# Recurrence and attention on eight cores: the priority tables that order each engine's work are replaced by larger ones

### What does this kernel compute?

```python
# layer 0: three steps of a GRU over aggregated messages
A = (adj != 0).astype(x.dtype)
h = x
for i in range(3):
    m = jnp.einsum('bnd,de->bne', h, weight[i])
    aggr = jnp.einsum('bst,bsd->btd', A, m)
    gi = aggr @ w_ih.T + b_ih
    gh = h @ w_hh.T + b_hh
    r = sigmoid(i_r + h_r); z = sigmoid(i_z + h_z)
    n = tanh(i_n + r * h_n)
    h = (1.0 - z) * n + z * h
x = layernorm(x + h)

# layer 1: 8 heads; layers 2 and 3 are the same with one head
h = x @ proj_kernel + proj_bias
logit = leaky_relu((h @ a1)[:, :, None] + (h @ a2)[:, None, :], 0.2)
attn = softmax(where(G == 1, logit, NEG_INF), axis=2)   # layer 2: axis=1
x = layernorm(x + attn @ h)                             # layer 2: elu(attn @ h)
```

### Which lines change?

The table `LEAN` had one number for each attention item and layer, for all engines alike, and the first layer's number also stood for the layer norm that ends the recurrence (`norm0`, `apply0`). It now has four entries for each item (the layer norm, and layers 1 to 3), and in each entry one number for TensorE and one for the other engines. The part `more0`, which had no number, takes that of the layer norm. The table `PAIR_LEAN` had one number for each pair; `SLOT_LEAN` has one for each of the 24 slots, for all engines alike. All the numbers are new. The names `gates_r`, `gates_z` and `pre` in the new tuple belong to no task of this kernel. The tasks, what each waits for, the modelled durations, the tiles and the instructions of each task stay as they are; the orders of the engines and the number and places of the fills are worked out anew from the new numbers.

```diff
-LEAN = [[1513265, 4656678, 173881], [16253, -13034, 2244641], [-1367378, 2152529, 2588646], [-1797917, 882177, 36488], [607023, -1428411, -2147343], [629068, -2124745, 1911906], [3590359, 1646090, -778489], [-673060, 2050164, 367366], [-669447, 1013920, 369190]]
-PAIR_LEAN = [1245610, -3436, 1408674, -2018956, -2771778, 1233468, 1088886, -1244905]
+LEAN = [
+    [(0, -963449), (36435, 348515), (-2501220, -726055), (-739604, -838443)],
+    [(0, 312646), (18616, -334320), (-2073507, -122668), (275609, -2129690)],
+    [(0, -329976), (-535320, -223568), (361, -629648), (247380, 322326)],
+    [(0, -1170267), (-6867, -733284), (-89152, 275830), (-789321, 500907)],
+    [(0, -1176414), (23171, -2674840), (-2190358, -1069770), (-2554747, -2302099)],
+    [(0, -2961747), (-447245, -2500490), (-2965880, -202221), (-729578, -2192986)],
+    [(0, 343614), (-15645, -1085494), (-2185094, -494242), (-687411, -712772)],
+    [(0, -2549493), (-2882273, 175534), (-119202, 286864), (456396, 368457)],
+    [(0, -2272180), (-125548, 250400), (-556792, -307753), (81492, -860221)],
+]
+SLOT_LEAN = [261886, -113433, -311979, -625116, -982257, -984510, -1074313, -16669, -196919, -319649, -2533808, 267121, 425745, -1073255, -2503466, -2154327, -47121, -845711, -2212801, -255664, -532907, -368818, -2148403, -2496523]
+SLOT_TASKS = ("agg", "gates_h", "gates_u", "gates_r", "gates_z", "gates_rz", "gates_hn", "pre", "gru", "split", "turn")
...
-def leaning(part):
+def leaning(engine, part):
 
     what, *arg = part
     if what == "att":
         q, j = arg[0], arg[1]
-        return LEAN[q][CONTENT[ITEMS[q][2]][j][0] - 1]
-    if what in ("norm0", "apply0"):
-        return LEAN[arg[0]][0]
-    if what in ("agg", "gates_h", "gates_u", "gates_rz", "gates_hn", "gru", "split", "turn"):
-        return PAIR_LEAN[SLOTS[arg[0]][0]]
+        return LEAN[q][CONTENT[ITEMS[q][2]][j][0]][engine != "pe"]
+    if what in ("norm0", "apply0", "more0"):
+        return LEAN[arg[0]][0][1]
+    if what in SLOT_TASKS:
+        return SLOT_LEAN[arg[0]]
     return 0
...
-    urgency = {t: level[t] + leaning(t[1]) for t in T}
+    urgency = {t: level[t] + leaning(*t) for t in T}
```

### What did one profiled run look like?

The page is one execution under the profiler, slowest core; times in us unless marked ns, Lnnn a source line. Parts: engine busy times, 40 slices in busy tenths (PEclk is TensorE's granted clock), DMA queues, the critical chain, the costliest instruction groups (busy, mean ns, idle before and its releaser), DMA issues.

```text
span 415.0 us, 10091 instructions; the slowest of 8 cores (412.4 to 415.0 us)
## 1 busy us (share of the span) xinstructions
PE 404.0 (97%) x3708; PEld 381.9 (92%) x3708; DVE 264.8 (64%) x676; ACT 274.8 (66%) x792; POOL 178.3 (43%) x425
## 2 busy tenths in 40 slices
PE   7999999999999999999999999999999999999993
PEld 6999999999999999999999999999999998889992
DVE  3776434765665667686646766774576567758873
ACT  2354424346788856757768866458775969999783
POOL 1052315233428244835524444651554413616665
PEclk9999999999999999999999999999999999999997
DMA  6830000110100000220000000000000000000002
GB/s 182 261 130 2 2 0 2 39 27 12 55 2 1 2 2 21 62 67 9 2 25 2 2 2 0 27 2 2 2 0 28 2 0 2 3 2 2 3 2 101
DMA packets 6815, 11.26 MB, mean 27 GB/s; under 512 B 880, under 2 KB 2288, under 8 KB 6768
## 3 DMA queue, kind: packets, MB, share of 16 engines
q1 hardware_dynamic: 6768, 10.63, 8.3%
HBM read 8.53 MB, written 2.10 MB: 26 GB/s over the span
## 4 chain that ended last, share of the span: by engine, by line
PE 94%; DVE 2%; DMA 2%; issue 1%; SPq 0%; POOL 0%; POOLq 0%; ACT 0%; DVEq 0%
PE gates_rz L789 11%; PE gates_rz L791 11%; PE gates_rz L790 11%; PE gates_ih L789 6%; PE gates_ih L790 5%; PE gates_ih L791 5%; PE node_bank L865 5%; PE node_bank L847 5%; PE att_bank L807 5%; PE att_bank L1002 3%; PE att_bank L1027 3%; PE att_bank L789 3%; PE att_bank L791 2%; PE att_bank L790 2%; PE node_bank L917 2%; PE att_bank L949 2%
## 5 line engine op out<-in xcount | busy, mean ns | idle before, releaser
L709 POOL TENSOR_TENSOR hn<-h_feat,tr 128x256 f32<-128x256 f32 x48 | 36.1, 752 | 70.9 <-ACT tr L1078 70.5
L789 PE MATMUL gates_rz<-h_hi,whh_hi 128*128 128x256 f32 x192 | 57.6, 300 | 0.5 <-issue 0.5
L789 PE MATMUL gates_rz<-u_hi,wc_hi 128*128 128x256 f32 x192 | 56.6, 295 | 0.0
L791 PE MATMUL gates_rz<-u_hi,wc_lo 128*128 128x256 f32 x192 | 53.7, 279 | 0.0
L791 PE MATMUL gates_rz<-h_hi,whh_lo 128*128 128x256 f32 x192 | 53.6, 279 | 0.0
L790 PE MATMUL gates_rz<-u_lo,wc_hi 128*128 128x256 f32 x192 | 53.6, 279 | 0.0
L790 PE MATMUL gates_rz<-h_lo,whh_hi 128*128 128x256 f32 x192 | 53.6, 279 | 0.0
L1107 ACT ACTIVATE prob<-prob,mtop 128x128 f32<-128x128 f32 x128 | 49.6, 392 | 2.8 <-DVE mtop L1317 2.7
L1251 DVE SCALAR_TENSOR_TENSOR hn<-tr,hn 128x256 f32<-128x256 f32 x48 | 22.8, 476 | 40.3 <-ACT hn L1073 40.2
L1067 ACT ACTIVATE tr<-gates_rz,half_b 128x256 f32<-128x256 f32 x48 | 22.7, 473 | 36.2 <-PE gates_rz L791 35.0
L789 PEld LDWEIGHTS gates_rz<-h_hi,whh_hi 128*128 128x128 f32 x192 | 36.2, 188 | 1.6 <-issue 1.6
(11 more groups left out here) (243 smaller groups left out, 1329.9 us busy)
## 6 DMA issues: line engine op xcount, KB each, us to landing
h_feat<-in_xT SPq DMA_DIRECT2D x8, 256.0 KB, 4.5
x_in<-in_x SPq DMA_DIRECT2D x8, 256.0 KB, 5.6
out<-result SPq DMA_DIRECT2D x7, 256.0 KB, 2.0
adj_in<-in_adj SPq DMA_DIRECT2D x8, 128.0 KB, 5.8
y<-in_wT SPq DMA_DIRECT2D x2, 256.0 KB, 5.6
xn<-in_wih SPq DMA_DIRECT2D x2, 256.0 KB, 5.0
y<-in_whh SPq DMA_DIRECT2D x2, 256.0 KB, 7.0
below<-in_wih SPq DMA_DIRECT2D x1, 256.0 KB, 3.9
```

The source lines that it names most:

```text
L709: pool.tensor_tensor(dd[c][:], h_feat[r][:, c, :], nn[c][:], ALU.subtract).then_inc(d_ready[c], 1)
L789: pe.matmul(o, w_hi, x_hi, start=start, stop=False, skip_group_check=True)
L791: return pe.matmul(o, w_lo, x_hi, start=False, stop=stop, skip_group_check=True)
```

### What were the times without the change?

| | |
|---|---|
| time, median of 3 runs | 416.23 us (416.06 to 416.8) |
| span of the profiled execution | 415.0 us on the slowest core (412.4 to 415.0) |
| TensorE busy | 404.0 us, 97% of the span |
| TensorE weight loads busy | 381.9 us, 92% |
| VectorE busy | 264.8 us, 64% |
| ScalarE busy | 274.8 us, 66% |
| GpSimd busy | 178.3 us, 43% |
| TensorE share of the chain that ended last | 94% |
| mean granted TensorE clock, all cores | 0.994 to 0.998 |

### Did it help?

The edit hardly moved the run time (-0.41%).

The changed kernel takes 414.71 us (median, 414.58 to 415.32) where the kernel before, timed beside it, takes 416.8 us. The ratio is 0.9959 with a 95% interval of 0.9946 to 0.9971: faster by 0.41%, 1.7 us of 416.2. The medians lie 2.1 us apart, but the medians here count executions in a slower state too (one of seven of the kernel before, 436.45 us), which the ratios leave out. The forecast was faster, by 3.6 us. The direction came true and the size did not: by the ratio the gain is just under half of what was forecast.

What follows compares the result with a forecast made beforehand. The prediction took TensorE to bound the kernel, with part of its busy time being fills. A fifth of 18.1 us of fills turned into work gave 3.6 us, so 416.2 - 3.6 = 412.6 us, range 406.5 to 418.5 us.

Steps and rivals of the forecast that it cites:

- Step 1: Whole kernel: TensorE bounds it, busy for 318.98 of 320 us in the recurrence and 56.44 of 57 us after.
- Step 2: From 350 us on: 324 fills, 18.1 us, are the room; a fifth turns into work, 3.6 us.
- Step 3: Last recurrence slot: attention moved behind it brings it earlier; each microsecond moved brings the end nearer by about one.
- Step 4: From TensorE's last product to the end: the last item's layer norm and store, 8.0 us, stay.
- strongest way to the other side: Slot 23 loses to attention work, last slot ends 3 us later, more fills follow: 419.2 us; slower by over 0.2%: 0.27.

### Why the direction was right and the size wrong

**The main cause of the outcome.** The new orders shorten the tail: the stretch from the four transposes that end the last slot of the recurrence (a slot is one step of one pair of graphs) to TensorE's last products on the chain. It holds the last pair's attention. It went from 57.25 to 54.58 us on core 0 and lost the same 2.67 us on all eight cores. This is a shorter path and not only fewer fills (the small products of the identity matrix that keep TensorE busy and compute nothing that is used): with no fill in the tail of either kernel it was 54.84 us in the old order and 52.35 us in the new one. But TensorE's list was full of fills there, and in these kernels the shorter path showed only as fills were withdrawn with it. The new order with the old number of fills there, 324 instead of 279, needed 57.03 us, and the kernel took 417.66 us, slower than before. The old order with the new number needed 55.94 us. The measured 2.67 us so are the two together: the scheduler found smaller gaps and put 45 fills fewer into them. On TensorE's own list that is 2.5 us of fills and a wait of 0.6 us for VectorE that went away, less some 0.4 us, the rest of the sum, in which stand 8 more useful products. Which engine's order makes the path shorter was not tried.

**Step 1, TensorE bounds the kernel.** In the recurrence it stood; behind it TensorE only looked so, as step 2 shows. TensorE was busy for 318.98 of the 320 us up to 350 us before and for 318.79 after. The waits changed little on balance: 0.7 us of waits in the recurrence went away on every core, and 0.9 us came on three of the eight.

**Step 2, the fills behind the recurrence are the room, and a fifth of them, 3.6 us, turns into work: this step failed.** It took all 324 fills at 0.056 us, 18.1 us, for room, and nothing measured stood behind the fifth. The price of a fill was right: 25 of them took 1.40 us in the changed kernel. The Trainium skill, "TensorE: Matmul & The Clock Gate", section "Wait — 56ns, not 53.3ns?", gives 55.6 ns from start to start for products of 128 columns at the full clock, and the trace agrees. But the room was not 18.1 us. Half of the fills taken out (186) gave 2.6 us of time, all 344 taken out gave 2.0 us. Most of the rest became waits of TensorE for the other engines. So the most that taking out fills gave, of the two amounts tried, was 2.6 us of 416. Nor did work take their place. Of 3364 useful products the changed kernel has 388 in the tail where the kernel before has 380. The change took out 20 fills on balance, 20 x 0.056 = 1.1 us, not the 65 that a fifth of 324 is, and moved 25 others from the tail to the place ahead of the transposes.

The Trainium skill says in "Perfetto Trace Analysis", section "Identifying the Most-Contended Engine", that the busy share of matmuls is not a good measure of how close TensorE is to its limit. The page's reason is that pipelined instructions look smaller in a trace. The traces here agree that the share misleads, and add the fills as a second reason: TensorE was 97% busy, and with half of the fills it did the same useful work in 2.6 us less.

**Step 3, the last slot comes earlier, and every microsecond moved behind it counts for one: this failed too.** The last product of the last slot's gates (its last large product on TensorE) came 1.4 us earlier on core 0 (342.35 to 340.96 us), with 24 useful products fewer ahead of it. But 16 more useful products and 25 more fills now stand between it and the transposes, and the transposes, which hand over to the last pair's attention, came later, at a median over the cores of 348.44 instead of 347.82 us. From the gates' last product to the transposes it is 5.7 us before and 7.6 us after, on every core. The fills there are not the reason: with no later fills it was 5.3 and 7.2 us on core 0. VectorE shows it. On core 0 the last step of the slot's update goes from GpSimd (POOL) to VectorE (DVE); before:

```profile
345.28 0.73 POOL L709 TENSOR_TENSOR hn<-h_feat,tr 128x256 f32<-128x256 f32 x1 [0.92 <-ACT tr L1078]
346.04 0.43 DVE L1259 SCALAR_TENSOR_TENSOR hn<-tz,hn 128x256 f32<-128x256 f32 x1 [0.76 <-POOL hn L709]
```

and after:

```profile
345.00 0.73 POOL L720 TENSOR_TENSOR hn<-h_feat,tr 128x256 f32<-128x256 f32 x1 [4.04 <-ACT tr L1089]
345.35 0.42 DVE L1343 TENSOR_TENSOR y<-att_bank,rz 128x256 f32<-128x256 f32 x1 [0.48 <-PE att_bank L1027]
...
346.89 0.39 DVE L1270 SCALAR_TENSOR_TENSOR hn<-tz,hn 128x256 f32<-128x256 f32 x1
```

GpSimd was done at 345.73 us, and VectorE took the result only 1.16 us later, behind attention tasks (`y`, `stats`, `mv`), where before it took it at once (346.01 to 346.04 us). The same happens one step earlier, with 1.15 us between ScalarE's `hn` and the VectorE task of the slot that takes it, where it was 0.03 us. In the new table slot 23, the last one, has one of the lowest numbers on all engines, which fits; that this number is what delays it was not tried by itself.

The prediction had named this delay as its strongest way to the other side, at 3 us. It happened at 0.6 us between the two medians, which alone would be within what these medians vary by from run to run (347.7 to 348.5 us over six runs of the old order). The times say the same more firmly: with 324 fills in the tail of the new order the two tails were equal within 0.3 us (57.03 and 57.25 us), and the new order took 417.66 us against 416.69 us, 1.0 us more. The loss ahead of the tail did not turn the result.

**Step 4, the 8.0 us from TensorE's last product on the chain to the end stay.** They did: 8.1 us after.

**The sum with measured terms.** 2.67 us gained in the tail less 0.6 us lost ahead of it is 2.1 us on the median core, whose span went from 413.65 to 411.55 us. On the slowest core it was 1.5 us; the slowest core after is one of the three with the new wait of 0.9 us. The time fell by 1.7 us. Against the forecast of 3.6 us, the tail gave 2.67 us, and the way to the last slot, which was to give the gain, cost 0.6 us.

**What holds the tail.** Neither ScalarE nor VectorE alone. I had thought of ScalarE, which was busy for 9.4 to 9.7 of each 10 us in its first 30 us. Ten extra ScalarE copies there, 4.1 us, lengthened the tail by 1.49 us, and 4.1 us of extra VectorE work lengthened it by 1.12 us. Both engines have slack somewhere on the way. That the last pair's chain of short steps over all engines holds the tail is what is left, and it is argued, not shown: GpSimd got no such load. How the 1.1 to 1.5 us divide between chain and engine is open.

**The parts of the change.** With the 24 slot numbers kept and the other engines given TensorE's numbers for the attention, the kernel took 436.5 us in one run. So the slot numbers do not carry the gain alone; whether the numbers by engine could was not tried.

### What carries over to other kernels?

Fills that keep TensorE busy hide its gaps: where they stand, a row of 10.00 busy of 10.00 us says neither that TensorE is the limit nor that the fills are room. Take half of them out and see: here 186 fills of 0.056 us each, 10.4 us, were worth 2.6 us. When an order is changed, the fills have to be sized anew for its gaps, since a fill too many on a full TensorE costs nearly its whole time (45 of them cost 2.45 us here). And a part of a set of priorities can be far worse than the old set (436.5 against 416.7 us here), so a set is to be timed whole before its parts are judged. What a stretch gains has to be read together with what comes ahead of it: the 2.67 us of the tail were 1.7 us in the time.

### What was not expected of the hardware?

With no later fills in the old order TensorE was idle for 1.95 and 2.58 us of the 10 us from 358 and from 368 us on, and kept the full clock of 2.4 GHz in both stretches. The granted clock was 0.98 of that at 398 to 403 us and fell to 1.2 GHz only at 403 to 406 us, after a stretch of 5 us in which TensorE had been busy for 2.58 us, and the last four products took 1.92 us there instead of the 1.08 us of the same four with all fills. With half of the fills the clock of the old order was still 0.96 of the full one at 403 to 406 us, and the time was 0.6 us (old order) and 0.9 us (new order) below that without fills.
